# Norm statistics three groups ahead, with row transfers and setup products in another order

## The diff under test

The sums of squares and the power run three groups ahead instead of two, and x is loaded with four consecutive tokens on a partition, so that the store of the row writes four neighbouring numbers from each partition. In SyncE's order the row's store comes at the head of an iteration and its load behind the load of the weight source; the stores of the weight chunk come behind the load of transposed x. For norm 2 the columns of the sum of squares are taken with a stride, and its row is stored in the same contiguous manner. In setup the product g of group 0 is computed ahead of v_w proj_w, which gets its own four PSUM banks and semaphores (`vp_ps`, `vp_full`, `vp_hi_done`, `vp_lo_done`), with `qk_high`, `qk_low`, `vp_high` and `vp_low` in place of `high_part` and `low_part`. In the MLP, loads of the next pair's `hn` and stores of the output are issued at other slots.

```diff
     cmap = column_map(KH)
 
-    x_groups = x.rearrange("(g b) t d -> g t b d", b=GB)
+    x_groups = x.rearrange("(g b) (q j) d -> g (b q) j d", b=GB, j=GB)
     xT_chunks = xT.rearrange("(k p) t -> p k t", p=P)
     x2T_chunks = x2T.rearrange("(k p) t -> p k t", p=P)
     outT_chunks = outT.rearrange("(k p) t -> p k t", p=P)
...
         wvT_sb, wp_sb = at(48, "wvT_sb", [P, KD, D]), at(56, "wp_sb", [P, KD, D])
-        wv_hi, wv_lo, wp_hi = (at(64 + 8 * i, n, [P, KD, D], F32R) for i, n in enumerate(("wv_hi", "wv_lo", "wp_hi")))
+        wv_hi, wv_lo, wp_hi = (at(kb, n, [P, KD, D], F32R) for kb, n in ((64, "wv_hi"), (120, "wv_lo"), (80, "wp_hi")))
         wp_lo = at(176, "wp_lo", [P, KD, D], F32R)
         condT_sb = at(188, "condT_sb", [P, KD, B])
...
         col_ps, attn_col_ps = ps[5], ps[3]
+        vp_ps = [ps[2 * c + 1] for c in range(KD)]
         score_b = score.rearrange("p (b t) -> p b t", b=GB)
 
...
@@ -295,8 +297,7 @@
 
             def norm1_to_row(m):
                 sp.wait_ge(rstd_done, m + 1)
-                sp.dma_start(rs[m].rearrange("(b p) -> p b", p=P), rstd[:],
-                             allow_slow_non_contiguous=True).then_inc(rstd_stored, 16)
+                sp.dma_start(rs[m].rearrange("(p j) -> p j", p=P), rstd[:]).then_inc(rstd_stored, 16)
 
             def load_norm1_row(m):
                 sp.wait_ge(rstd_stored, 16 * m + 16)
...
@@ -329,12 +330,12 @@
             def load_hn_part(m, k):
                 sp.dma_start(hn[:, k, :], x2T_chunks[:, k, PAIR * m:PAIR * m + PAIR]).then_inc(hn_loaded[k], 16)
 
-            def hn_free(m):
+            def hn_free(m, operands=7):
                 if m == 0:
                     for r in range(WOUT):
                         sp.wait_ge(w_stored[r], 16 * (7 * CHUNKS // WOUT))
                 else:
-                    sp.wait_ge(op_lo_done, 7 * m)
+                    sp.wait_ge(op_lo_done, 7 * (m - 1) + operands)
                 for n in (2 * m, 2 * m + 1):
                     sp.wait_ge(x2_stored[n % 3], x2_halves(n))
 
...
@@ -345,8 +346,7 @@
 
             def norm2_to_row(m):
                 sp.wait_ge(rstd2_done, m + 1)
-                sp.dma_start(rs2[m].rearrange("(b p) -> p b", p=P), rstd2[:],
-                             allow_slow_non_contiguous=True).then_inc(rstd2_stored, 16)
+                sp.dma_start(rs2[m].rearrange("(p j) -> p j", p=P), rstd2[:]).then_inc(rstd2_stored, 16)
 
             def load_norm2_row(m):
                 sp.wait_ge(rstd2_stored, 16 * m + 16)
...
@@ -379,36 +379,40 @@
             load_x_tok(1)
             sp.wait_ge(prod_full[KD - 1], 1)
             load_xT(1)
-            norm1_to_row(1)
-            load_norm1_row(1)
-            load_x_tok(2)
             sp.wait_ge(film_full, 1)
             sp.dma_start(f2w_sb[:], f2w_chunks).then_inc(loaded["f2w"], 16)
+            norm1_to_row(1)
+            load_x_tok(2)
+            load_norm1_row(1)
 
 
             for n in range(GROUPS):
-                if n == 0:
-                    sp.wait_ge(prod_full[KD - 1], 2)
-                    load_xT(2)
-                else:
+                if n + 2 <= LAST:
+                    norm1_to_row(n + 2)
+                if n > 0:
                     store_x2(n - 1, 1)
-                    if n + 2 <= LAST:
-                        sp.wait_ge(x2_stored[(n - 1) % 3], x2_halves(n - 1))
-                        load_xT(n + 2)
-                    if n - 1 < CHUNKS:
-                        store_w_chunk(n - 1)
                 if n < CHUNKS:
                     load_w_src(n)
+                if n + 2 <= LAST:
+                    if n == 0:
+                        sp.wait_ge(x_scaled, KD)
+                    load_norm1_row(n + 2)
+                    if n == 0:
+                        sp.wait_ge(vp_full[KD - 1], 1)
+                    else:
+                        sp.wait_ge(x2_stored[(n - 1) % 3], x2_halves(n - 1))
+                    load_xT(n + 2)
+                if 0 < n <= CHUNKS:
+                    store_w_chunk(n - 1)
+                if n == 0:
+                    load_x_tok(3)
                 if n == CHUNKS:
                     load_hn(0)
                 if n == 12:
                     norm2_to_row(0)
                     load_norm2_row(0)
-                if n + 3 <= LAST:
-                    load_x_tok(n + 3)
-                if n + 2 <= LAST:
-                    norm1_to_row(n + 2)
-                    load_norm1_row(n + 2)
+                if n + 4 <= LAST:
+                    load_x_tok(n + 4)
                 if n == LAST:
                     for w in range(RING):
                         load_slot(w)
...
@@ -428,13 +432,13 @@
                     if p > 0 or i >= RING:
                         load_slot(stream(p, 0, i))
                     if p > 0:
-                        if i in (1, 3, 5) and p < PAIRS - 1:
-                            load_hn_part(p + 1, (i + 1) // 2)
-                        if i == 7:
+                        if i == 3 and p < PAIRS - 1:
+                            load_hn_part(p + 1, 3)
+                        if i == 8:
                             store_out(p - 1, 1, 0, down_c21, p)
-                        if i == 9:
+                        if i == 12:
                             store_out(p - 1, 0, 0, down_c11, p)
-                        if i == 13:
+                        if i == 17:
                             store_out(p - 1, 0, 1, down_c12, p)
                     if p < PAIRS - 1:
                         if i == 23:
@@ -454,9 +458,9 @@
                         sp.dma_start(xres[:, k, :], x2T_chunks[:, k, PAIR * p:PAIR * p + PAIR]).then_inc(xres_loaded[k], 16)
                     if i == 54:
                         store_out(p, 1, 1, down_c22, p + 1)
-                    if i == 55 and p + 2 < PAIRS:
-                        hn_free(p + 2)
-                        load_hn_part(p + 2, 0)
+                    if i in (40, 43, 55) and p + 2 < PAIRS:
+                        hn_free(p + 2, 5 if i < 55 else 7)
+                        load_hn_part(p + 2, (40, 43, 55).index(i))
             last = PAIRS - 1
             store_out(last, 1, 0, down_c21, PAIRS)
             store_out(last, 0, 0, down_c11, PAIRS)
...
@@ -519,19 +523,21 @@
                 nc.gpsimd.tensor_tensor(both[:, :, :, 1, :], src, both[:, :, :, 0, :].bitcast(F32),
                                         ALU.subtract).then_inc(w_split, 1)
 
-            norm1(0)
-            norm1(1)
+            for m in range(3):
+                norm1(m)
             for n in range(GROUPS):
                 if n < CHUNKS:
+                    if n == 0:
+                        pool.wait_ge(vp_full[KD - 1], 1)
                     sum_weights(n)
                     for i in range(7):
                         if i == 3:
-                            norm1(n + 2)
+                            norm1(n + 3)
                         if n == 0 and i == 4:
                             pool.wait_ge(film_full, 2)
                         split_weights(n, i)
-                elif n + 2 <= LAST:
-                    norm1(n + 2)
+                elif n + 3 <= LAST:
+                    norm1(n + 3)
                 if n == 11:
                     norm2(0)
 
...
@@ -574,7 +578,8 @@
                 if j == 0:
                     pe.wait_ge(h_hi_done, GB * m + GB)
                 if m == 0:
-                    pe.wait_ge(prod_lo[j], 2)
+                    for c in range(KD):
+                        pe.wait_ge(prod_lo[c], 1)
                 else:
                     pe.wait_ge(v_read, GB * (m - 1) + j + 1)
                 for k in range(KD):
...
@@ -621,8 +626,9 @@
             def sum_features(m, squares, into):
 
                 pe.wait_ge(sq_added, 3 * m + 3)
-                for b in range(2 * GB):
-                    mm = pe.matmul(into[:, b:b + 1], squares[:, 0, tokens(b)], ones_r[:, 0:1].bitcast(F32),
+                of_rest = squares[:, 0, :].rearrange("p (t j) -> p j t", j=2 * GB)
+                for j in range(2 * GB):
+                    mm = pe.matmul(into[:, j:j + 1], of_rest[:, j, :], ones_r[:, 0:1].bitcast(F32),
                                    start=True, stop=True)
                 mm.then_inc(stat_full, 1)
 
...
@@ -682,31 +688,33 @@
                 mm = pe.matmul(ps[5][:, 0:P], ident[:], ident[:], start=True, stop=True)
             mm.then_inc(warmed, 1)
             for k in range(KD):
-                weight_product(0, k, wq_hi, wq_lo, wk_hi, wk_lo)
+                weight_product(0, k, gv, prod_full, wq_hi, wq_lo, wk_hi, wk_lo)
             pe.wait_ge(loaded["vecs"], 16)
             pe.wait_ge(loaded["condT"], 16)
+            for j in range(2 * KD):
+                if j % KD == 0:
+                    pe.wait_ge(f1w_loaded[j // KD], 16)
+                film_product(0, f1w_sb, j)
+            column_product(col_ps, 0, wkT_sb, col("bq"), None)
+            column_product(col_ps, KD, wqT_sb, col("bk"), cols_full)
+            for j in range(KD):
```

(105 more changed lines are left out.)

## The program it belongs to

```python
def rmsnorm(x, w):
    return x * jax.lax.rsqrt(jnp.mean(x * x, axis=-1, keepdims=True) + EPS) * w

def film(x, cond, w, b):
    scale, shift = jnp.split(cond @ w + b, 2, axis=-1)
    return x * (1.0 + scale[:, None, :]) + shift[:, None, :]

# x: 64 x 128 x 512, cond: 64 x 512, hidden width 2048, float32
x_in = x
h = film(rmsnorm(x, norm1_w), cond, film1_w, film1_b)
Q = h @ q_w + q_b
K = h @ k_w + k_b
V = h @ v_w + v_b
scores = jnp.einsum('bnd,bmd->bnm', Q, K) * D ** (-0.5)
attn = jax.nn.softmax(scores, axis=-1)
out = jnp.einsum('bnm,bmd->bnd', attn, V)
x = x_in + (out @ proj_w + proj_b)
x_in = x
h = film(rmsnorm(x, norm2_w), cond, film2_w, film2_b)
h = jax.nn.gelu(h @ mlp_w1 + mlp_b1, approximate=False) @ mlp_w2 + mlp_b2
return x_in + h
```

## Baseline

| | before |
|---|---|
| time, median of 3 runs | 1958.31 us (1956.57 to 1962.69) |
| profiled execution, own time | 1959.42 us |
| profiled execution, span | 1957.5 us |
| PE busy, whole span | 1810.6 us (92%) |
| VectorE, ScalarE, GpSimd busy | 1162.4, 864.3, 179.5 us |
| busy in 250 to 300 us, of 50 us | PE 35.80, GpSimd 22.25, granted clock 0.83 |
| busy in 550 to 600 us, of 50 us | PE 50.00, GpSimd 5.18, granted clock 1.00 |
| busy in 800 to 1200 us, of 400 us | PE 393.65, granted clock 0.99 |
| PE waiting for probs from 150 us on | 106.0 us in 8 waits, the longest 16.0 us |
| PE waiting for ring slots from 150 us on | 17.2 us in 9 waits |

### One profiled run, no edit

One profiled execution on the slowest core, in us unless ns is written; L12 is line 12 of the kernel. 1 busy time (PEld: TensorE's weight loads), 2 busy tenths in 40 slices (PEclk: granted clock), 3 DMA queues, 4 the chain that ended last, 5 costly groups with the idle time before them and its releaser, 6 DMA issues.

```text
span 1957.5 us, 23417 instructions
## 1 busy us (share of the span) xinstructions
PE 1810.6 (92%) x8606; PEld 1517.7 (78%) x8606; DVE 1162.4 (59%) x1551; ACT 864.3 (44%) x1450; POOL 179.5 (9%) x202
## 2 busy tenths in 40 slices
PE   6998777666899999999999999999999999999999
PEld 5886566555688878887887887887888788788887
DVE  2443222222555646865875884884786697587466
ACT  3433222222535435543553553653554454354344
POOL 0224443331000000000000000000000000000000
PEclk7898888888999999999999999999999999999999
DMA  7444444445433257686787678677677677777766
GB/s 223 135 167 167 167 166 167 167 167 188 140 109 91 77 180 218 236 274 179 233 278 190 203 267 235 189 244 247 207 236 262 206 232 279 192 229 232 205 213 210
DMA packets 219072, 391.87 MB, mean 200 GB/s; under 512 B 36176, under 2 KB 40272, under 8 KB 218960
## 3 DMA queue, kind: packets, MB, share of 16 engines
q1 hardware_dynamic: 218288, 390.11, 62.7%
q10 hardware_dynamic: 672, 0.26, 0.1%
HBM read 327.32 MB, written 62.98 MB: 199 GB/s over the span
## 4 chain that ended last, share of the span: by engine, by line
PE 73%; DMA 17%; POOL 4%; SPq 4%; ACT 1%; issue 1%; DVE 0%; POOLq 0%; DVEq 0%; ACTq 0%
PE psum L647 28%; PE psum L667 21%; PE psum L675 10%; PE psum L545 7%; DMA ring<-wu_scratch 4%; DMA rs_scratch<-rstd 4%; DMA w_src<-w_dram 4%; DMA x2T_scratch<-xT_in 2%; SPq L326 2%; PE psum L617 1%; POOL w_out L519 1%; PE psum L581 1%; PE psum L582 1%; PE psum L586 1%; DMA wp_sb<-wp_dram 1%; PE psum L561 1%
## 5 line engine op out<-in xcount | busy, mean ns | idle before, releaser
L647 PE MATMUL psum<-op_hi_P,ring 128*128 128x512 f32 x1792 | 558.0, 393 | 17.3 <-DMA ring<-wu_scratch 17.2
L667 PE MATMUL psum<-stage_hi,ring 128*128 128x512 f32 x1792 | 442.5, 389 | 0.0
L647 PEld LDWEIGHTS psum<-op_hi_P,ring 128*128 128x128 f32 x1792 | 337.5, 189 | 90.9 <-issue 21.6
L667 PEld LDWEIGHTS psum<-stage_hi,ring 128*128 128x128 f32 x1792 | 336.4, 188 | 69.7
L647 PE MATMUL psum<-op_lo_P,ring 128*128 128x512 f32 x896 | 350.6, 391 | 0.0
L828 ACT CAST stage_hi<-x 128x1024 fp32r<-128x1024 f32 x224 | 235.4, 1054 | 235.2 <-PE psum L667 223.1
L1156 DVE TENSOR_TENSOR stage_lo<-x,stage_hi 128x1024 fp32r<-128x1024 f32 x224 | 273.5, 1224 | 72.3 <-ACT stage_hi L828 72.1
L812 ACT ACTIVATE x<-x,vecs 128x512 f32<-128x512 f32 x192 | 138.1, 723 | 329.8 <-DVE x L1143 329.7
L675 PE MATMUL psum<-stage_lo,ring 128*128 128x512 f32 x896 | 239.5, 389 | 0.0
L647 PEld LDWEIGHTS psum<-op_lo_P,ring 128*128 128x128 f32 x896 | 169.4, 189 | 36.0
L675 PEld LDWEIGHTS psum<-stage_lo,ring 128*128 128x128 f32 x896 | 168.2, 188 | 35.0
(11 more groups left out here) (140 smaller groups left out, 2174.7 us busy)
## 6 DMA issues: line engine op xcount, KB each, us to landing
ring<-wu_scratch SPq DMA_DIRECT2D x448, 256.0 KB, 3.2
ring<-wd_scratch SPq DMA_DIRECT2D x448, 256.0 KB, 2.8
x_tok<-x_dram SPq DMA_DIRECT2D x16, 1024.0 KB, 11.6
xT_in<-xT_dram SPq DMA_DIRECT2D x16, 1024.0 KB, 6.6
x2T_scratch<-xT_in SPq DMA_DIRECT2D x32, 512.0 KB, 5.1
hn<-x2T_scratch SPq DMA_DIRECT2D x32, 512.0 KB, 6.4
xres<-x2T_scratch SPq DMA_DIRECT2D x32, 512.0 KB, 5.3
out_dram<-xres SPq DMA_DIRECT2D x32, 512.0 KB, 4.9
```

The costliest lines, as they stand in the source:

```text
L647: mm = pe.matmul(to, wt, b, start=q in FRESH and t == 0, stop=t == len(steps) - 1, skip_group_check=True)
L667: mm = pe.matmul(bank(q, dt), a[:, dt, part, :], stage_hi[r][:, e, :], start=q in FRESH and ss == 0 and e == 0 and part == 0, stop=False, ...
```

## On the chip

The kernel now needs 7.0% less time.

The changed kernel takes 1820.03 us (median of 4 runs, 1819.22 to 1822.37), beside 1957.44 us (1954.63 to 1962.69) for the kernel before on the same chip. The ratio is 0.9297, 95% interval 0.9275 to 0.9319: 137.4 us less. The profiled execution took 1819.76 us with a span of 1818.0 us.

A forecast was written before the change was run, and what follows sets the result against it. The prediction took a loop through the DMA queue, not PE, to bound the slow attention groups, and summed 1958 - 110 (groups) - 6 (setup) - 4 (MLP) = 1838 us, range 1822 to 1868 us.

The forecast's parts named there:

- The groups are held by a loop through the queue, and the change opens it.: Attention groups preparing weights: a serial loop through the DMA queue makes them 43.7 us each, against 30.6 us without weight preparation.
- The row moves a group ahead, so nothing waits for GpSimd.: Attention groups: the row stored at an iteration's head was computed a chunk earlier, so no transfer behind it waits for GpSimd's middle.
- The contiguous row should shorten the store too.: Attention groups: four contiguous numbers per partition should shorten the row store, 11.60 us before; no separate gain given.
- 31 to 32 us a group, with 20 us of GpSimd and some 10 us for its source, so 110 us saved.: Attention groups: GpSimd's turn near 31 us, about PE's own group; nine groups save 12.2 us each, 110 us.
- Setup gains 6 us.: Setup: G and first norm go before v and projection weights, where PE waited 16.4 us for qk_lo; 6 us gained.
- the doubt: Setup: the first norm's own row and FiLM coefficients still have to arrive, limiting the gain to 6 us.
- The MLP gains 4 us by other slots for loads and stores.: MLP: PE waited 17.2 us for ring slots; earlier hn loads and later stores may return 4 us.
- The other side, 1968 us, with the queue still serial.: Rival: source load held behind x2 store keeps groups at 49 us or more, PE idles in setup; 0.01 chance of slower.

## Afterwards

### Why the prediction was right in direction and too small

The kernel got 137.4 us faster, from 1957.4 to 1820.0 us (ratio 0.9297, 0.9275 to 0.9319). The main cause is that the attention groups that prepare weights no longer wait for SyncE's queue: from the first to the last transpose of the probabilities the traces show 585.1 us before and 462.5 us after, 122.6 us of the 139.5 us between the two spans. The prediction was 1838 us in a range of 1822 to 1868 us; it had the direction and the place, and missed the size, just beyond the fast end.

- *The groups are held by a loop through the queue, and the change opens it.* Right. Before, SyncE waited in each group 20.2 us for the inverse root, 9.4 us for the row's store and 4.9 us for the x2 store. With the old order of the loop put back in the new kernel it took 1884.1 us, first to last transpose 523.8 us in place of 462.5 us. With the row of norm 1 stored as single numbers again and the new order kept, the groups took 472.9 us: the order by itself gives 112.2 of the 122.6 us.
- *The row moves a group ahead, so nothing waits for GpSimd.* True of the new kernel, but not what was needed. With the rows back at the end of an iteration, two groups ahead, and only the weight source still loaded first, it took 1821.0 us (ratio 0.9326, 0.931 to 0.9341), no measurable difference. With the rows as new and the source back behind the seven weight stores it took 1858.9 us, and with the rows at the end as well 1884.1 us. So with the short row store the source's place is worth 39 to 63 us, and the rows' place 25 us, but only where the source is late.
- *The contiguous row should shorten the store too.* Said, and given no time of its own. Made alone it is half of the groups' gain: in the old kernel only the new layout of norm 1 gave 1885.4 us (ratio 0.9646, 0.9624 to 0.9669), 64.8 us from the groups, because a store of 8.2 to 11.6 us inside the loop became one of 1.4 to 2.6 us and the loop 39 to 40 in place of 47 to 49 us. Under the new order it adds only 10.4 us in the groups, as PE's own time is reached. The Trainium skill, in DMA: Bandwidth & Descriptors, section Rules for kernel authors, says that a last dimension that isn't contiguous becomes one descriptor for each element. The trace agrees: packets under 512 B fell from 36176 to 22864, by 13312, which is 16 rows of 512 less 128 and 8 rows of 1024 less 128.
- *31 to 32 us a group, with 20 us of GpSimd and some 10 us for its source, so 110 us saved.* This is the term that failed most. The stretch of nine groups that it stood on, from the x2 store behind group 0 to group 9's output product, took 393.6 us before and 267.6 us after (101.2 to 368.8 us), 126 us less. A group takes 30.3 us, PE's own time, not 31 to 32 us: the 10 us taken for the source were those of a load behind the stores (11.44 us in one group of the trace before), and ahead of them it lands in 5.7 us in the median. That GpSimd's turn is close to PE's was right: in one group it ended a chunk at 222.4 us, 0.1 us before SyncE issued the x2 store that stands ahead of the next source load. Nine times 1.2 us, from 31.5 to 30.3 us, is 10.8 us. The other 5 us are that the stretch ends at the start of an output product, a few microseconds short of nine whole groups, and whole groups were set against it.
- *Setup gains 6 us.* It gained 16.3 us (first transpose at 107.0 and 90.7 us). The prediction subtracted for a first row that arrives late, but that row had become fast as well: store and load took 6.5 and 6.6 us. With the layout alone in the old kernel the first transpose came 7.8 us earlier; in the new kernel with the loop's old order it came 7.1 us earlier again, which is the new setup order, and the loop's new order gave 1.4 us. With scattered rows under the new order it came at 113.1 us, later than in the old kernel: the doubt was right for the old store and wrong for the new one.
- *The MLP gains 4 us by other slots for loads and stores.* It gained 0.6 us, and by another mechanism. The 17.2 us of waits for ring slots did go. With norm 2's old layout put back and the new slots kept, 15.5 us of them returned, since SyncE then waits in line for the scattered row of norm 2: the new slots by themselves did not remove them. What took the gain back is the strided operand of the sums. PE's busy time in the MLP rose from 1243.7 to 1260.3 us, by 16.7 us. Of these, 13.3 us are the sums (26.2 us in place of 12.9 us), and right behind six of the seven the granted clock fell to 1.2 GHz for 3.4 to 6.8 us. The same layout costs 3.5 us in group 11 (first to last transpose 459.0 us with it undone, 462.5 us with it): the sums take 3.58 us in place of 1.68 us, and 3.4 us at 1.2 GHz follow. The contiguous row and the stride stand in the diff; the prediction priced neither.
- *The other side, 1968 us, with the queue still serial.* It did not come. The source load still has to follow GpSimd's whole chunk, but no wait of SyncE for GpSimd is recorded between 110 and 340 us, and the row and x behind the source have a group of slack.

The range was too narrow at its fast end: its bound of 1822 us left 16 us beyond the sum, while the group term was 16 us and the setup term 10 us too small in the same direction. The other way went only the MLP term, 3.4 us too large, and 3.4 us more from group 9's output product to the last transpose, in group 11.

### What to carry to other kernels

Where one engine issues all transfers in order, write down its turn of the loop with every wait in it, and price each part of a change against that turn and against the floor of the bounding engine: here norm 1's layout alone was worth 70 us, the rest of the change without it 102 us (ratio 0.9475), and both 137 us, since PE's 30.3 us a group stops the gain. What a part is worth depends on which part is already in. A layout that makes a small store contiguous takes its stride from somewhere else; look at who reads the strided operand. Load what the slowest helper needs ahead of what it has already finished.

### What the runs showed of the hardware

Small stores have a price by their pieces: 2 KB in 512 pieces of 4 B took 8.2 to 14.1 us to land in the kernel before, the same 2 KB in 128 pieces of 16 B took 1.4 to 7.2 us in the kernel after, and once 11.6 us in the kernel with the source behind the weight stores.

A stationary operand read with a stride of eight float32 loads slower. The rows of the weight load for the sums of squares, first with consecutive tokens (the kernel before), then strided (after); min, median and max ns:

```profile
L625 PEld LDWEIGHTS psum<-ones_r,sq_mlp x112: 187/192/192, 712.0 to 1661.5; 128*128 128x128 f32 x112
```

```profile
L631 PEld LDWEIGHTS psum<-ones_r,sq_mlp x112: 316/335/336, 573.1 to 1523.1; 128*128 128x128 f32 x112
```

The Trainium skill, in SBUF — State Buffer, section Door 1, says that SBUF is read in lines of 16 bytes and that an access pays when each element lies in another line, so four float32 are as far as one strides for free. A stride of 32 bytes is beyond that, and 335 ns for 192 ns agrees. Behind these strided sums the granted clock fell: it was 1.00 while they ran in group 11 (420.7 to 424.4 us) and 0.50 from 425.0 to 428.4 us.

VectorE and GpSimd slowed each other once both were busy. VectorE's operations of the kernel after, 120 to 340 us (busy us, mean ns):

```profile
L1003 DVE TENSOR_TENSOR h_lo<-h,h_hi 128x512 fp32r<-128x512 f32 x30 | 34.1, 1193 | 0.0
L1014 DVE SCALAR_TENSOR_TENSOR key_bias<-h,wq_bk,key_bias 128x512 f32<-128x512 f32 x24 | 26.8, 1116 | 0.9
L1020 DVE SCALAR_TENSOR_TENSOR xT_in<-psum,attn_col,xT_in 128x512 f32<-128x512 f32 x30 | 22.2, 747 | 24.0 <-PE psum L622 22.5
```

In the kernel before, from 200 to 450 us, the same three took 684, 752 and 751 ns; there VectorE did them while GpSimd waited for its source. In the kernel after itself, from 400 to 550 us, where GpSimd has no weights to prepare, the first is back at its old time:

```profile
L1003 DVE TENSOR_TENSOR h_lo<-h,h_hi 128x512 fp32r<-128x512 f32 x16 | 10.0, 683 | 0.0
```

GpSimd's subtractions of a weight part went from 1285 to 1607 ns in the median. The third operation, with one input in PSUM, kept its time. The Trainium skill, in SBUF — State Buffer, section Who interferes with whom, says that a VectorE instruction with two SBUF inputs contends with a GpSimd instruction that reads SBUF, and one with at most one such input, outside VectorE's 2-port modes, doesn't; these rows agree. It cost PE nothing in these groups: VectorE was busy for at most 31.1 of 50 us from 150 to 350 us, and PE had no wait there.
